# Which engine makes the lower halves: probabilities on GpSimd, outputs and normalised x on VectorE

## The chip, the cores and the metric

The kernel runs on one core of a Trainium2 chip. The metric is the device time of one execution in microseconds, the median of several runs. The engines are called as in the profile: PE (TensorE, matmuls; PEld is its weight loads), DVE (VectorE), ACT (ScalarE), POOL (GpSimd) and SP (SyncE, which issues most DMAs).

## The reference

64 sequences of 128 tokens with 128 features go through a cross-attention layer with 16 heads (context of 120 tokens), and then through a mixture of 8 experts in which each expert picks 32 tokens of each sequence. All arrays are float32. Cut to what matters here:

```
xn = layernorm(x)
q, k, v = split_heads(xn @ Wq.T), split_heads(ctx @ Wk.T), split_heads(ctx @ Wv.T)
w = softmax(q @ k.T * D**-0.5 + bias)
x = x + (w @ v merged over heads) @ Wp.T
x = x + experts(layernorm(x))
```

## The kernel before

The kernel gets near-float32 products out of 16-bit matmuls: a float32 array is split into an upper half (its cast to float16) and a lower half (the array minus the upper half, in float16). A product is then three matmuls: upper by upper, lower by upper, upper by lower. Only the scores are multiplied in float32. So each split costs a cast and a subtraction, and the change is about which engine does these.

The first part, `attention`, is one software pipeline. The loop variable t runs from -1 to 67; I call one value of t a slot. A slot has four steps, g = 0 to 3, one for each group of four heads. Each engine has a program of its own, in a fixed order written out by hand, and the engines meet only through semaphores (`wait_ge`, `then_inc`). In step (t, g):

- PE makes the scores of sequence t-1, group g (line 678), the values of sequence t (lines 663 to 665), the output projection of a group eight steps back (lines 705 to 707), the products of probabilities and values four steps back (lines 721 to 723), and queries and keys of sequence t. At the end of step 2 it turns the normalised x of sequence t+1 (lines 752, 753), for which it waits for both halves, `xn_hi` and `xn_lo`. It makes the scores of a group only after DVE has reduced those of the group before (`neg_ready`, line 674).
- DVE begins each step with the scores (line 520): it adds the bias and finds the row maximum of each head, into `neg` and `negmax`. Then come, among others, the row sums' reciprocal (557), the values' lower half (562), the normalised outputs `o_sb` (570), and at the end of the step the lower half of the probabilities of the group before (597). In step 0 it makes the statistics of the next x (536), in step 1 the normalised x `xn` (542) and `xn2` for the experts (584), in step 2 the lower half of a slice of the expert weights (591).
- ACT takes values and queries and keys out of PSUM (435, 441), makes the upper half of the outputs (449), which sits five steps back (`SPLIT_LAG`), and then the four exponentials of the group (484), once `neg` is there. It keeps two buffers of probabilities, so an exponential waits for the lower half of two groups before (`p_lo_ready`, 482).
- POOL makes the upper half of the probabilities (`upper_parts`, 325) of each group and the lower half of the outputs (`lower_o`, 333), and once a slot, in this order among them: `vpe` and `rstd` (345, 353), the two halves of the context (360, 367), the two halves of the normalised x (374, 377) and a lower half for the experts (386).
- SP sends a group's probabilities and outputs, both halves of each, through one transposing DMA (`turn`, 276) once both lower halves are there, and loads the inputs of later slots between.

After the last sequences, DVE also does the routing of the experts in the drain of this pipeline. Then `experts` runs. Its POOL and DVE lines come up below for what they show: POOL subtracts the lower halves of the hidden units (1302) and of the outputs (1308), DVE multiplies (1344) and compares to make one-hot matrices (1328).

Of the kernel before, what the change touches and what calls it, by code (L numbers as in the profile page):

```python
# [5 lines left out]
ALU = mybir.AluOpType  # L6
# [11 lines left out]
SPLIT_LAG = PV_LAG + 1  # L18
# [61 lines left out]
def attention(nc, v):  # L80
    x, ctx_t, bias, wqkv_t, wp_t, gate_t, ffn_w = (v[n] for n in (
        "x", "ctx_t", "bias", "wqkv_t", "wp_t", "gate_t", "ffn_w"))
    S, B, D, K, HD, H, DH, E = (v[n] for n in ("S", "B", "D", "K", "HD", "H", "DH", "E"))
# [6 lines left out]
    with ExitStack() as ctx:  # L90
        def sb(name, shape, dt):
            return ctx.enter_context(nc.sbuf_tensor(name, shape, dt))
# [7 lines left out]
        sem = v["sem"]  # L100
# [17 lines left out]
        xn = sb("xn", [S, D], F32)  # L118
        xn_hi = sb("xn_hi", [S, D], F16)
        xn_lo = sb("xn_lo", [S, D], F16)  # L120
# [8 lines left out]
        probs = two("probs", [S, GH, K], F32)  # L129
        BLOCKS = 2 * GH + 2 * GP  # L130
        parts = [sb(f"parts{i}", [S, BLOCKS, 128], F16) for i in range(GROUPS)]
        p_parts = [parts[i][:, 0:2 * GH, :].rearrange("p (a b) c -> p a b c", a=2) for i in range(GROUPS)]
# [6 lines left out]
        o_sb = two("o_sb", [S, GH, DH], F32)  # L139
        rsum = sb("rsum", [S, GH], F32)  # L140
        o_parts = [parts[i][:, 2 * GH:, :].rearrange("p (a b) (c d) -> p a (b c) d", a=2, c=2) for i in range(GROUPS)]
# [18 lines left out]
        pool_chain = sem("pool_chain")  # L160
# [2 lines left out]
        xn_ready, xn2_ready = sem("xn_ready"), sem("xn2_ready")  # L163
        xg_ready = sem("xg_ready")
        xT_written, x2T_written = sem("xT_written"), sem("x2T_written")
        xn_parts_ready, xT_ready, x2T_ready = sem("xn_parts_ready"), sem("xT_ready"), sem("x2T_ready")
        qk_written, qk_ready = sem("qk_written"), sem("qk_ready")
        v_written, v_hi_ready, v_lo_ready = sem("v_written"), sem("v_hi_ready"), sem("v_lo_ready")
        scores_written, neg_ready, probs_ready = sem("scores_written"), sem("neg_ready"), sem("probs_ready")
        p_hi_ready, p_lo_ready = sem("p_hi_ready"), sem("p_lo_ready")  # L170
        moved = [sem(f"moved{i}") for i in range(GROUPS)]
        pv_written, o_ready = sem("pv_written"), sem("o_ready")
        o_hi_ready, o_lo_ready = sem("o_hi_ready"), sem("o_lo_ready")
# [21 lines left out]
        def live(b):  # L195

            return not isinstance(b, int) or 0 <= b < B
# [9 lines left out]
        def alone(eng):  # L207

            eng.nop(nofuse=True)
# [11 lines left out]
        def behind(t, g, k):  # L221

            return t - 1 + (g - k) // GROUPS, (g - k) % GROUPS
# [75 lines left out]
        @block.gpsimd  # L299
        def _(pool):  # L300
            pool.memset(ident[:, :], 0.0).then_inc(pool_chain, 1)
            pool.memset(half[:, :], -0.5).then_inc(const_ready, 1)
            pool.memset(vpe[:, :], 1.0).then_inc(const_ready, 1)
            pool.memset(mv[:, :, :], 1.0).then_inc(const_ready, 1)
            for i in range(2):
                pool.memset(v_hi[i][:, :, DH:OW], 1.0).then_inc(const_ready, 1)
            pool.wait_ge(pool_chain, 1)
            pool.affine_select(out=ident[:, :], in_=ident[:, :], compare_op=ALU.not_equal, fill=1.0,
                               base=0, pattern=[[-1, 128]], channel_multiplier=1).then_inc(const_ready, 1)
            pool.iota(iota[:, :], pattern=[[1, 128]], base=0, channel_multiplier=0,  # L310
                      allow_small_or_imprecise_dtypes=True).then_inc(const_ready, 1)
            pool.wait_ge(const_ready, 7)
            pool.tensor_copy(ident_h[:, :], ident[:, :]).then_inc(ident_h_ready, 1)

            def upper_parts(t, g):

                if live(t - 1):
                    n = 4 * (t - 1) + g
                    pool.wait_ge(probs_ready, n + 1)
                    if some(t - 1):  # L320
                        pool.wait_ge(moved[g], 16 * (t - 1))
                    elif g == 0:
                        pool.wait_ge(parts_cleared, GROUPS)
                    alone(pool)
                    pool.tensor_copy(p_parts[g][:, 0, :, 0:K], probs[g % 2][:, :, :]).then_inc(p_hi_ready, 1)  # L325

            def lower_o(t, g):

                b5, g5 = behind(t, g, SPLIT_LAG)
                if live(b5):  # L330
                    n = 4 * b5 + g5
                    pool.wait_ge(o_hi_ready, n + 1)
                    pool.tensor_tensor(o_parts[g5][:, 1, :, :], o_sb[g5 % 2][:, :, :], o_parts[g5][:, 0, :, :],  # L333
                                       ALU.subtract).then_inc(o_lo_ready, 1)

            def slot(t, par):
                c = chain(t)
                i = (par + 1) % 2
                lower_o(t, 0)

                pool.wait_ge(stats_ready, t + 2)
                if some(t + 1):
                    pool.wait_ge(rstd_ready, t + 1)
                alone(pool)
                pool.tensor_scalar(vpe[:, :], mv[:, :, 1], EPS, None, ALU.add).then_inc(vpe_ready, 1)
                pool.wait_ge(vpe_ready, t + 2)
                alone(pool)
                if some(upto(t + 1)):
                    pool.wait_ge(xn_ready, upto(t + 1))
                if some(t - 4):  # L350
                    pool.wait_ge(xn2_ready, t - 4)
                alone(pool)
                pool.tensor_tensor(rstd[:, :], vpe[:, :], half[:, :], ALU.pow).then_inc(rstd_ready, 1)
                if live(t + 1):

                    pool.wait_ge(loaded_ctx, (t + 2) * 16)
                    if some(4 * t):
                        pool.wait_ge(v_written, 4 * t)
                    alone(pool)
                    pool.tensor_copy(ctx_hi[i][:, :], ctx_f[i][:, :]).then_inc(pool_chain, 1)  # L360
                upper_parts(t, 0)
                lower_o(t, 1)
                if live(t + 1):

                    pool.wait_ge(pool_chain, c[0])
                    alone(pool)
                    pool.tensor_tensor(ctx_lo[i][:, :], ctx_f[i][:, :], ctx_hi[i][:, :],
                                       ALU.subtract).then_inc(ctx_ready, 1)

                    pool.wait_ge(xn_ready, t + 2)  # L370
                    if some(t + 1):
                        pool.wait_ge(xT_written, t + 1)
                    alone(pool)
                    pool.tensor_copy(xn_hi[:, :], xn[:, :]).then_inc(pool_chain, 1)
                    pool.wait_ge(pool_chain, c[1])
                    alone(pool)
                    pool.tensor_tensor(xn_lo[:, :], xn[:, :], xn_hi[:, :], ALU.subtract).then_inc(xn_parts_ready, 1)
                upper_parts(t, 1)
                lower_o(t, 2)
                upper_parts(t, 2)  # L380
                lower_o(t, 3)
                if live(t - 4):

                    pool.wait_ge(xg_hi_ready, t - 3)
                    alone(pool)
                    pool.tensor_tensor(xg_lo[:, t - 4, :], xn2[:, :], xg_hi[:, t - 4, :],
                                       ALU.subtract).then_inc(xg_ready, 1)
                upper_parts(t, 3)
                if isinstance(t, int) and t == 0:
                    for k in range(GROUPS):  # L390
                        pool.memset(parts[k][:, :, :], 0.0).then_inc(parts_cleared, 1)
                if isinstance(t, int) and t == 2:
                    columns = ident[:, :].rearrange("p (q j c g) -> p q j c g", q=4, j=4, c=E // 4)
                    for j in range(4):
                        for k in range(E // 4):
                            e = pool.tensor_copy(regroup[:, :, j, :, k], columns[:, :, j, k, :].rearrange("p q g -> p g q"))
                    e.then_inc(regroup_ready, 1)
                    pool.memset(pick[:, B // 4, :, :], 0.0).then_inc(pick_padded, 1)

            def chain(t):  # L400

                hi = 2 * (t + 1) if not isinstance(t, int) else 2 * min(t + 1, B)
                return [1 + hi + (k if live(t + 1) else 0) for k in (1, 2)]

            slots(pool, slot)

# [90 lines left out]
        def _(dve):  # L499
            dve.wait_ge(const_ready, 7)  # L500

            def step(t, par, g):

                n = 4 * (t - 1) + g
# [81 lines left out]
                if g == 2 and live(t):  # L586
# [3 lines left out]
                    alone(dve)  # L590
                    nc.vector.scalar_tensor_tensor(out=ffn_lo[:, at], in0=wst[par][:, :], scalar=WSCALE, in1=ffn_hi[:, at],
                                                   op0=ALU.mult, op1=ALU.subtract).then_inc(ffnw_ready, 1)
                b1, g1 = behind(t, g, 1)
                if live(b1):

                    dve.wait_ge(p_hi_ready, 4 * b1 + g1 + 1)
                    nc.vector.tensor_tensor(p_parts[g1][:, 1, :, 0:K], probs[g1 % 2][:, :, :],  # L597
                                            p_parts[g1][:, 0, :, 0:K], ALU.subtract).then_inc(p_lo_ready, 1)
                if isinstance(t, int) and t == 1 and g == 0:
                    dve.wait_ge(wp_hi_ready, 1)  # L600
                    nc.vector.scalar_tensor_tensor(out=wp_lo[:, :, :], in0=wp_sb[:, :, :], scalar=WSCALE,
# [897 lines left out]
```

## Time and profile before

| what | value |
|---|---|
| median of 3 runs | 1013.92 us (1013.63 to 1016.43) |
| the profiled execution | 1014.1 us, of which the profile's span is 1011.9 us |
| busy, share of the span | PE 96%, PEld 79%, DVE 87%, ACT 82%, POOL 73% |
| granted TensorE clock, mean | 0.987 |
| attention loop | to about 680 us; the experts from about 727 us |
| DMA, mean | 133 GB/s |

The shares are averages over two stages of different kind. In the attention stage PE and DVE are at nine tenths or more in nearly every slice of the profile, ACT near nine, POOL at seven. In the expert stage DVE, ACT and POOL are at five to seven tenths. The times below are counted from the start of the span.

### The profile page before, as it was taken

What the parts mean: (1) busy time and instruction counts of PE and PEld (TensorE: products, weight loads), DVE (VectorE), ACT (ScalarE), POOL (GpSimd) and SP (SyncE); (2) the same over time, 40 slices, a digit from 0 to 9 for tenths busy, and PEclk for the clock granted to TensorE, in tenths of its full rate; (3) what the DMA queues carried; (4) which work ended last, traced back from release to release, by engine and by line L of the source; (5) the groups of instructions that cost most, each with busy time, mean ns of one, the idle gap of its engine ahead of it and who ended that gap; (6) DMA issues with size and microseconds to landing.
All of it is one profiled execution on the core that took longest, in us unless ns stands there. A gap on an engine that the chain in (4) does not pass through costs nothing. (4 is left out here: it accounts for less than half of the span.)

```text
span 1011.9 us, 46451 instructions
## 1 busy us (share of the span) xinstructions
PE 966.9 (96%) x13544; PEld 798.6 (79%) x13544; DVE 879.6 (87%) x3910; ACT 832.9 (82%) x2468; POOL 735.2 (73%) x1154
## 2 busy tenths in 40 slices
PE   5999999999999999999999999996799999999996
PEld 4788888988889898898888988885466766666665
DVE  5999999999999999999999999999866566665555
ACT  5888999999999999999999999994577667676563
POOL 7777777777777777777777777775478767677674
PEclk9999999999999999999999999997799999999999
DMA  3998888988888888888888888887321232221122
GB/s 114 170 160 165 168 173 169 172 171 169 173 169 172 169 170 171 169 172 173 169 172 168 171 174 168 173 165 129 63 45 46 59 74 52 64 63 42 46 60 64
DMA packets 458833, 134.96 MB, mean 133 GB/s; under 512 B 434336, under 2 KB 452768, under 8 KB 458784
## 3 DMA queue, kind: packets, MB, share of 16 engines
q1 hardware_dynamic: 457920, 132.18, 67.0%
q10 hardware_dynamic: 864, 2.16, 0.6%
q8 instruction: 27, 0.44, 0.2%
q14 instruction: 22, 0.18, 0.1%
HBM read 16.58 MB, written 4.19 MB: 21 GB/s over the span
## 5 line engine op out<-in xcount | busy, mean ns | idle before, releaser
L484 ACT ACTIVATE probs<-neg,negmax 128x120 f32<-128x120 f32 x1024 | 320.3, 387 | 50.5 <-DVE negmax L520 50.1
L520 DVE CUSTOM_DVE_ANT_0 neg<-bk_s,bias_sb 128x120 f32<-128x120 f32 x1024 | 226.2, 274 | 4.8 <-PE bk_s L678 2.4
L325 POOL CAST parts<-probs 128x480 f16<-128x480 f32 x256 | 152.3, 595 | 98.9 <-ACT probs L484 98.8
L333 POOL TENSOR_TENSOR parts<-o_sb,parts 128x256 f16<-128x256 f32 x256 | 173.1, 676 | 49.5 <-ACT parts L449 49.4
L1302 POOL TENSOR_TENSOR hid<-hid_f,hid 128x512 f16<-128x512 f32 x127 | 168.5, 1333 | 41.2 <-ACT hid L1250 40.0
L678 PE MATMUL bk_s<-qk 64*128 64x120 f32 x2048 | 181.4, 295 | 7.7 <-issue 3.8
L597 DVE TENSOR_TENSOR parts<-probs,parts 128x480 f16<-128x480 f32 x256 | 171.7, 671 | 0.0
L678 PEld LDWEIGHTS bk_s<-qk 64*128 64x128 f32 x2048 | 135.1, 186 | 29.9 <-issue 9.1
L1344 DVE TENSOR_TENSOR hid_f<-bk_u,silu 128x512 f32<-128x512 f32 x127 | 87.5, 690 | 81.8 <-POOL hid L1302 37.9
L441 ACT COPY qk<-bk_a 128x496 f32<-128x496 f32 x256 | 146.5, 572 | 2.2 <-PE bk_a L665 2.2
L721 PE MATMUL bk_o<-v_hi,w_f 120*128 120x65 f16 x1024 | 121.5, 196 | 3.4 <-DVE o_sb L570 2.1
L723 PE MATMUL bk_o<-v_hi,w_f 120*128 120x65 f16 x1024 | 121.0, 194 | 0.0
L722 PE MATMUL bk_o<-v_lo,w_f 120*128 120x64 f16 x1024 | 120.6, 192 | 0.0
L663 PE MATMUL bk_a<-xT,x_in 128*128 128x128 f16 x512 | 113.2, 221 | 2.5 <-ACT qk L441 2.2
L1250 ACT CAST hid<-hid_f 128x512 f16<-128x512 f32 x127 | 78.4, 617 | 43.3 <-DVE hid_f L1344 42.3
L665 PE MATMUL bk_a<-xT,x_in 128*128 128x128 f16 x512 | 112.2, 219 | 0.0
L449 ACT CAST parts<-o_sb 128x256 f16<-128x256 f32 x256 | 105.7, 413 | 7.9 <-DVE o_sb L570 7.9
L664 PE MATMUL bk_a<-xT,x_in 128*128 128x128 f16 x512 | 112.1, 219 | 0.0
L664 PE MATMUL bk_a<-ctx_hi,x_in 128*128 128x120 f16 x512 | 111.0, 217 | 0.0
L665 PE MATMUL bk_a<-ctx_lo,x_in 128*128 128x120 f16 x512 | 111.0, 217 | 0.0
L663 PE MATMUL bk_a<-ctx_hi,x_in 128*128 128x120 f16 x512 | 110.8, 216 | 0.0
L705 PE MATMUL bk_y<-wp_hi,w_f 128*128 128x128 f16 x512 | 101.3, 223 | 7.0 <-DMA w_f<-parts 6.4
(207 smaller groups left out, 3456.7 us busy)
## 6 DMA issues: line engine op xcount, KB each, us to landing
y_all<-y SPq DMA_DIRECT2D x124, 64.0 KB, 2.0
wst<-ffn_w SPq DMA_DIRECT2D x64, 96.0 KB, 2.5
w_f<-parts SPq DMA_TRANSPOSE x264, 3.7
x_sb<-x SPq DMA_DIRECT2D x64, 64.0 KB, 2.3
out<-x_sb SPq DMA_DIRECT2D x16, 256.0 KB, 2.2
ctx_f<-ctx_t SPq DMA_DIRECT2D x64, 60.0 KB, 2.4
w_f<-wqkv_t ACTq DMA_DIRECT2D x3, 512.0 KB, 4.8
x_in<-wp_t ACTq DMA_DIRECT2D x1, 512.0 KB, 6.3
```

The lines of the kernel that those rows point to most:

```text
L325: pool.tensor_copy(p_parts[g][:, 0, :, 0:K], probs[g % 2][:, :, :]).then_inc(p_hi_ready, 1)
L333: pool.tensor_tensor(o_parts[g5][:, 1, :, :], o_sb[g5 % 2][:, :, :], o_parts[g5][:, 0, :, :], ALU.subtract).then_inc(o_lo_ready, 1)
L441: nc.scalar.copy(qk[pw][:, gw, :], bk_a[:, 0:QK]).then_inc(qk_ready, 1)
L484: e = nc.scalar.activation(probs[g % 2][:, i, :], neg[g % 2][:, i, :], ACT.Exp, bias=negmax[g % 2][:, i:i + 1], scale=-1.0)
L520: r = nc.vector.tensor_tensor_reduce(out=neg[g % 2][:, i, :], in0=bk_s[i % 2][:, (i // 2) * K:(i // 2 + 1) * K], in1=bias_sb[:, :], scale= ...
L597: nc.vector.tensor_tensor(p_parts[g1][:, 1, :, 0:K], probs[g1 % 2][:, :, :], p_parts[g1][:, 0, :, 0:K], ALU.subtract).then_inc(p_lo_ready, 1)
L663: nc.tensor.matmul(out, lh, rh, start=True, stop=False)
L664: nc.tensor.matmul(out, ll, rh, start=False, stop=False)
L665: return nc.tensor.matmul(out, lh, rl, start=False, stop=True)
L678: m = nc.tensor.matmul(bk_s[h][:, j * K:(j + 1) * K], qk[p1][r, g, j * S:(j + 1) * S], qk[p1][r, g, GP * S + j * K:GP * S + (j + 1) * K], ...
L721: nc.tensor.matmul(bk_o[:, i * OW:(i + 1) * OW], ph, v_hi[p2][0:K, h, :], start=True, stop=False)
L1302: nc.gpsimd.tensor_tensor(hid[1][par][:, ic, :], hid_f[ic % 2][:, :], hid[0][par][:, ic, :], ALU.subtract).then_inc(hid_lo_ready, 1)
```

## The change

POOL makes both halves of the probabilities: in `upper_parts`, right behind the cast, it waits for its own cast and subtracts. The function `lower_o` goes, and DVE makes the lower half of the outputs at the end of each step, where it made that of the probabilities. The lower half of the normalised x goes from POOL to DVE, at the end of step 1, with a new semaphore `xn_hi_ready` from POOL's cast. The counts of `pool_chain` are adjusted. Nothing else is altered: same operations, shapes and buffers.

```diff
                     alone(pool)
                     pool.tensor_copy(p_parts[g][:, 0, :, 0:K], probs[g % 2][:, :, :]).then_inc(p_hi_ready, 1)
-
-            def lower_o(t, g):
-                b5, g5 = behind(t, g, SPLIT_LAG)
-                if live(b5):
-                    n = 4 * b5 + g5
-                    pool.wait_ge(o_hi_ready, n + 1)
-                    pool.tensor_tensor(o_parts[g5][:, 1, :, :], o_sb[g5 % 2][:, :, :], o_parts[g5][:, 0, :, :],
-                                       ALU.subtract).then_inc(o_lo_ready, 1)
+                    pool.wait_ge(p_hi_ready, n + 1)
+                    alone(pool)
+                    pool.tensor_tensor(p_parts[g][:, 1, :, 0:K], probs[g % 2][:, :, :],
+                                       p_parts[g][:, 0, :, 0:K], ALU.subtract).then_inc(p_lo_ready, 1)

             def slot(t, par):
-                lower_o(t, 0)
...
                 upper_parts(t, 0)
-                lower_o(t, 1)
...
-                    pool.tensor_copy(xn_hi[:, :], xn[:, :]).then_inc(pool_chain, 1)
-                    pool.wait_ge(pool_chain, c[1])
-                    alone(pool)
-                    pool.tensor_tensor(xn_lo[:, :], xn[:, :], xn_hi[:, :], ALU.subtract).then_inc(xn_parts_ready, 1)
+                    pool.tensor_copy(xn_hi[:, :], xn[:, :]).then_inc(xn_hi_ready, 1)
                 upper_parts(t, 1)
-                lower_o(t, 2)
                 upper_parts(t, 2)
-                lower_o(t, 3)
...
@@ VectorE, end of step(t, par, g)
-                b1, g1 = behind(t, g, 1)
-                if live(b1):
-                    dve.wait_ge(p_hi_ready, 4 * b1 + g1 + 1)
-                    nc.vector.tensor_tensor(p_parts[g1][:, 1, :, 0:K], probs[g1 % 2][:, :, :],
-                                            p_parts[g1][:, 0, :, 0:K], ALU.subtract).then_inc(p_lo_ready, 1)
+                b5, g5 = behind(t, g, SPLIT_LAG)
+                if live(b5):
+                    dve.wait_ge(o_hi_ready, 4 * b5 + g5 + 1)
+                    nc.vector.tensor_tensor(o_parts[g5][:, 1, :, :], o_sb[g5 % 2][:, :, :], o_parts[g5][:, 0, :, :],
+                                            ALU.subtract).then_inc(o_lo_ready, 1)
+                if g == 1 and live(t + 1):
+                    dve.wait_ge(xn_hi_ready, t + 2)
+                    nc.vector.tensor_tensor(xn_lo[:, :], xn[:, :], xn_hi[:, :], ALU.subtract).then_inc(xn_parts_ready, 1)
```

## Rows read from the trace of the kernel before

**Rows 1.** Windows, loop: us; busy PE, PEld, DVE, ACT, POOL (instructions); clock, DMA, GB/s

```profile
300.00:407.50 107.50, 106.11 (x1726) 96.07 (x1727) 107.06 (x571) 100.83 (x336) 82.23 (x155) 1.00 0.88 171
```

**Rows 2.** One source line, 300 to 407 us: ns min/median/max, first and last start

```profile
L377 POOL TENSOR_TENSOR xn_lo<-xn,xn_hi x11: 652/656/659, 301.0 to 406.6; 128x128 f16<-128x128 f32 x11
```

**Rows 3.** Waits, 300 to 407.2 us: total us, times, longest

```profile
POOL parts L325 <- ACT probs L484: 14.3, 20, 0.8
```

**Rows 4.** Timeline of POOL: start us, us, operation [idle before, and releaser]

```profile
300.55 0.29 POOL L374 CAST xn_hi<-xn 128x128 f16<-128x128 f32 x1
300.99 0.66 POOL L377 TENSOR_TENSOR xn_lo<-xn,xn_hi 128x128 f16<-128x128 f32 x1
...
304.56 0.67 POOL L333 TENSOR_TENSOR parts<-o_sb,parts 128x256 f16<-128x256 f32 x1 [0.37 <-ACT parts L449]
...
306.22 0.58 POOL L325 CAST parts<-probs 128x480 f16<-128x480 f32 x1 [0.60 <-ACT probs L484]
...
307.81 0.22 POOL L345 TENSOR_SCALAR vpe<-mv 128x2 f32<-128x2 f32 x1
308.27 0.98 POOL L353 TENSOR_TENSOR rstd<-vpe,half 128x2 f32<-128x2 f32 x1 [0.23 <-POOL vpe L345]
...
309.44 0.58 POOL L325 CAST parts<-probs 128x480 f16<-128x480 f32 x1
...
310.62 0.41 POOL L367 TENSOR_TENSOR ctx_lo<-ctx_f,ctx_hi 128x120 f16<-128x120 f32 x1
310.98 0.29 POOL L374 CAST xn_hi<-xn 128x128 f16<-128x128 f32 x1
```

**Rows 5.** Timeline of DVE, the same stretch

```profile
301.28 0.27 DVE L520 CUSTOM_DVE_ANT_0 neg<-bk_s,bias_sb 128x120 f32<-128x120 f32 x1
...
302.09 0.08 DVE L520 DVE_READ_ACCUMULATOR2_ANT negmax<- 128x1 f32 x1
...
302.82 0.34 DVE L591 SCALAR_TENSOR_TENSOR ffn_lo<-wst,ffn_hi 128x192 f32 x1
303.09 0.64 DVE L597 TENSOR_TENSOR parts<-probs,parts 128x480 f16<-128x480 f32 x1
303.65 0.27 DVE L520 CUSTOM_DVE_ANT_0 neg<-bk_s,bias_sb 128x120 f32<-128x120 f32 x1
...
309.46 0.65 DVE L542 TENSOR_SCALAR xn<-x_sb,mv,rstd 128x128 f32 x1
```

**Rows 6.** Timeline of ACT, the same stretch

```profile
302.20 1.25 ACT L484 ACTIVATE probs<-neg,negmax 128x120 f32<-128x120 f32 x4 [0.41 <-DVE negmax L520]
...
304.07 0.41 ACT L449 CAST parts<-o_sb 128x256 f16<-128x256 f32 x1
...
304.80 1.26 ACT L484 ACTIVATE probs<-neg,negmax 128x120 f32<-128x120 f32 x4
```

**Rows 7.** Source lines of two subtractions on POOL; columns as in rows 2

```profile
L333 POOL TENSOR_TENSOR parts<-o_sb,parts x41: 665/671/681, 299.6 to 405.2; 128x256 f16<-128x256 f32 x41
...
L1308 POOL TENSOR_TENSOR y<-y_f,y x31: 1154/1157/1166, 739.3 to 997.7; 128x512 f16<-128x512 f32 x31
```

**Rows 8.** Timeline of the expert stage, 818 to 822 us, POOL and DVE

```profile
818.27 1.16 POOL L1308 TENSOR_TENSOR y<-y_f,y 128x512 f16<-128x512 f32 x1 [0.93 <-ACT y L1256]
818.41 2.10 DVE L1328 TENSOR_TENSOR hot_t<-iota,pick 128x1024 f16<-128x1024 f32 x1
```

**Rows 9.** Timelines of the expert stage, 731 to 734 us, DVE and POOL

```profile
731.51 1.22 DVE L1328 TENSOR_TENSOR hot_t<-iota,pick 128x1024 f16<-128x1024 f32 x1
...
731.80 1.95 POOL L1302 TENSOR_TENSOR hid<-hid_f,hid 128x512 f16<-128x512 f32 x1 [0.94 <-ACT hid L1250]
```

**Rows 10.** Timeline of PE: start us, us, operation

```profile
302.52 0.71 PE L678 MATMUL bk_s<-qk 64*128 64x120 f32 x8
...
305.29 0.71 PE L678 MATMUL bk_s<-qk 64*128 64x120 f32 x8
```

More of the change, by code:

```diff
@@ L165, in attention @@
         xT_written, x2T_written = sem("xT_written"), sem("x2T_written")
+        xn_hi_ready = sem("xn_hi_ready")
         xn_parts_ready, xT_ready, x2T_ready = sem("xn_parts_ready"), sem("xT_ready"), sem("x2T_ready")
@@ L400, in chain @@
             def chain(t):
-                hi = 2 * (t + 1) if not isinstance(t, int) else 2 * min(t + 1, B)
-                return [1 + hi + (k if live(t + 1) else 0) for k in (1, 2)]
+                hi = t + 1 if not isinstance(t, int) else min(t + 1, B)
+                return [1 + hi + (k if live(t + 1) else 0) for k in (1,)]
             slots(pool, slot)
```

## The prediction

> **What bounds the kernel now.** I read the page first: its slices show the attention loop up to about 680 us, with PE and DVE at nine tenths or more throughout, then the expert stage, which the change does not touch. So the loop is the place, and the stretch from 300 to 407.5 us stands for it. There DVE is busy 107.06 of 107.50 us and PE 106.11, ACT 100.83 and POOL 82.23 [rows 1]. One slot (a value of t, four groups g) lasts (406.6 - 301.0) / 10 = 10.56 us by the recurrence of the line that splits the normalised x [rows 2]. PE and DVE are both full and POOL has about a quarter of its time free, most of it waiting for the exponentials [rows 3]. By busy time alone the change looks right: it gives POOL work and DVE relief. But PE is full too, so freeing DVE can give back at most PE's own idle share, 1.3% of the loop. And POOL's waiting is not spread out: POOL works in a fixed order, and the change puts long work ahead of something that DVE waits for. So the question is the round trip between the engines, for which I read the timelines [rows 4 to 6].
>
> **The prices of the moved pieces.** On DVE a subtraction of two SBUF operands took 0.34 us for 192 columns and 0.64 for 480, and the next instruction started 0.27 and 0.56 us after it [rows 5]. On that line 256 columns cost a step of 0.33 us (duration 0.41) and 128 columns a step of 0.20 (duration 0.27). Per slot DVE gives up 4 x 0.56 and takes 4 x 0.33 + 0.20: it gains 0.72 us. On POOL a two-input subtraction took 0.671 us for 256 columns and 1.157 for 512 [rows 7], 1.90 ns a column, so 480 columns cost about 1.10 us. As bounds I take 0.58, which the one-input cast of the same shape took [rows 4], and 1.16, the row for 512. I keep 1.10, since shape and types are those of the two rows it lies between. POOL gives up 4 x 0.67 + 0.66 and takes 4 x 1.10, and a wait for its own cast ahead of each: 0.15 us, as between the end of xn_hi (300.84) and xn_lo (300.99) [rows 4].
>
> The Trainium skill (GPSIMD Engine Reference, section 4.1, Engine selection) speaks against the move: it puts two-input elementwise work on VectorE, with GpSimd about twice as slow. By it the lower half would be 2 x 0.64 = 1.28 us, and the sum below 60 x 2 x 0.18 = 22 us more, about 1105 us; the rows of POOL itself say 1.10, so I do not use it.
>
> **The new round trip.** After the change POOL's order in a slot is: vpe, rstd, ctx_hi, upper and lower probabilities of group 0, ctx_lo, xn_hi, then the probabilities of groups 1, 2, xg_lo, 3. DVE makes xn_lo at the end of step 1 and waits there for xn_hi. Behind that wait stand the scores' reduction (neg) of group 2 and all DVE work after it; for neg wait ACT's exponentials of group 2, and PE's scores of group 3. Those exponentials lead to POOL's next work, and that to the next xn_hi: a ring, whose length is a lower bound of the slot. Its pieces, all start to start:
> - xn_hi's end to DVE: 0.08 (ACT's 304.07 + 0.41 to POOL's 304.56) [rows 4, 6].
> - xn_lo: 0.20.
> - neg of group 2 to the first exponential: 301.28 to 302.20, 0.92 [rows 5, 6].
> - exponentials of group 2 to those of group 3: 2.60. ACT does them in order with its copies between, and nothing between was idle [rows 6].
> - exponentials of group 3 to POOL's cast: 304.80 to 306.22, 1.42 [rows 4, 6].
> - cast and lower half of group 3: 0.58 + 0.15 + 1.10 - 0.05 = 1.78; successive POOL instructions overlap by 0.05, as ctx_lo's end (310.62 + 0.41 = 311.03) and the next start (310.98) show [rows 4].
> - vpe, rstd and ctx_hi: 307.81 to 309.44, 1.63 [rows 4].
> - cast and lower half of group 0: 1.78.
> - ctx_lo 0.36 and xn_hi 0.29: 0.65 [rows 4].
>
> The sum is 11.06 us against 10.56 now. Today the ring is shorter by the two lower halves with their waits, and the lower half that DVE makes follows a group later, where nobody in this ring waits for it.
>
> **The collisions.** The expert stage shows what POOL and DVE do to one another when both work on two SBUF operands. DVE's one_hot alone took 1.22 us and the POOL subtraction that began inside it 1.95 instead of 1.16; it ended 1.02 after DVE's end (732.73 to 733.75) [rows 9]. Where POOL began first, DVE's op took 2.10 and ended 1.08 after POOL's end (819.43 to 820.51) [rows 8]. POOL's own op was not lengthened there. So whoever begins second waits for the other's whole instruction and then needs its duration less 0.14. The cast makes DVE wait too: the tensor_scalar that began 0.02 after a cast of the probabilities lasted 0.65, to just behind the cast's end [rows 4, 5]. After the change POOL works nearly all the time, so DVE's new two-operand subtractions will meet it. On the ring that is:
> - xn_lo starts 0.08 after zero (the end of xn_hi) while POOL's cast of group 1, queued behind xn_hi, runs from -0.05 to 0.53. xn_lo ends at 0.53 + 0.13, the next DVE instruction starts at 0.59 instead of 0.28: 0.31.
> - o_lo of step 0 falls into POOL's lower half of group 3, ends 0.27 after it, and vpe (0.22) behind it 0.08 later, 0.35 instead of 0.17: 0.18.
> - o_lo of step 1 falls behind ctx_lo, ends 0.27 after it, and xn_hi 0.15 later, 0.42 instead of 0.24: 0.18.
>
> That is 0.67 us and a slot of 11.73. Each collision lies between 0 (the other engine happens to be idle) and about 0.41, the whole of o_lo; I take them as placed, because on the ring POOL is never idle where they fall. The Trainium skill (SBUF — State Buffer, section Terms) calls the port pair of these two engines exclusive, held for a full instruction, the loser blocked. By that rule the sum is the one with collisions, 1083 us, and without it 1043; rows 8 and 9 agree with it.
>
> **What else moves.** The transposing DMAs wait in SP's queue for both lower halves. POOL makes a group's lower probabilities directly behind its upper ones, where DVE made them one group later, so SP has them no later; o_lo comes at the end of DVE's step, where the lower probabilities came. ACT's exponentials wait for the lower half of two groups before, which ends over 1 us earlier on the ring. DVE's new wait for the upper half of the outputs (o_hi) costs nothing: ACT made it at 304.07 to 304.48 [rows 6], over a microsecond before the end of that DVE step. PE needs no more than 2.77 us from one scores matmul to the next (302.52 to 305.29) [rows 10] and waits in the ring for neg of group 2. These cost nothing as long as the ring is the longest. In the drain DVE gives up nine lower probabilities and takes five extra o_lo besides: 8 x 0.23 + 0.56 - 5 x 0.33, about 1 us gained, as DVE sets that stretch.
>
> **The sum.** Slots 1 to 62 have both the lower probabilities and a next x. I count 60, as slack at the start absorbs the first two: 60 x (11.73 - 10.56) = 70 us, less 1. On the profiled execution's 1014.1 us (span 1011.9) that is 1083; the median of the runs, 1013.92, is 0.02% from it.
>
> **The rivals.**
> - The ring without collisions: 60 x 0.50 = 30 us, less 1: 1043. For it: each collision's place is worked out, and a shift of half a microsecond moves it off the ring. Against: POOL is hardly ever idle.
> - No change: the wait for xn_hi is hidden, PE remains the bound, 1014. It decides at a ring of 10.56, which would need 0.5 us less than the rows give even without collisions.
> - Faster: POOL subtracts 480 columns at the pace of the cast, 0.58 [rows 4]. The ring is then 11.06 - 2 x 0.52 = 10.02, DVE's wait at xn_hi vanishes, and what DVE gives up shows. PE stays, so at most its idle 1.3% of 64 x 10.56 = 676 us comes back, 9 us: 1005. The point from which it decides is a lower half of about 0.85 us, without collisions. Against: the two-input rows on both sides [rows 7].
> - Dearer: 1.16 for each lower half (+0.12) and the last two collisions at 0.30 each (+0.24): a slot of 12.09, 1105.
>
> **How the numbers follow.** Forecast (1065 to 1100) 0.55; ring without or with some collisions (1035 to 1065) 0.23; dearer 0.07; no change 0.07; faster 0.08. The likeliest gives 1083. The range from 1035 to 1106 takes in the first three and leaves about 0.17 out. A measurement of this kernel can tell about 0.3%: faster 0.08, same 0.07, slower 0.85.
>
> **What would show it.** In the changed profile: slots of 11.1 to 11.8 us; DVE idle ahead of xn_lo, released by POOL's xn_hi, once a slot, 0.3 to 1 us; PE waiting about 1 us a slot, near the scores of group 3, for neg; POOL's lower halves at 1.1 us; o_lo well over 0.41 us in many cases and xn_lo near 0.6. If lower halves take under 0.85 us, or DVE shows no wait for xn_hi, the forecast is wrong. If the waits are there but the two-operand lines keep their free durations, only the collisions are wrong. If the expert stage after the loop changes its length, something is at work that I have not seen.

## The result, and the profile of the changed kernel

The changed kernel takes 1071.45 us (median of 4 runs, 1070.98 to 1072.31) where the kernel before took 1014.04 beside it (1013.63 to 1016.43): a ratio of 1.0556, with a 95% interval of 1.0543 to 1.057. The forecast was 1083, the range 1035 to 1106. The profiled execution has a span of 1069.1 us (before: 1011.9).

All of the loss lies in the attention loop. One source line of the expert stage, in the kernel before and then in the changed one, with its first and last start: the stage begins 58.0 us later, and takes the same 261 us from its first to its last start (the difference in the last starts is 57.5).

```profile
L1105 PEld LDWEIGHTS bk_y<-ffn_hi,hid x496: 97/98/153, 734.1 to 995.4; 128*128 128x128 f16 x166
```

```profile
L1097 PEld LDWEIGHTS bk_y<-ffn_hi,hid x496: 97/98/153, 792.1 to 1052.9; 128*128 128x128 f16 x166
```

The same window of the loop as in [rows 1], now of the changed kernel: only POOL is busier than before, by 5.6 us; PE, DVE, ACT and DMA all do less in the same time. No engine is full any more.

```profile
300.00:407.50 107.50, 100.07 (x1578) 88.92 (x1576) 99.87 (x530) 91.61 (x307) 87.80 (x132) 1.00 0.80 156
```

The slot, from the line that makes `xn_hi` (between 300 and 412 us), is (405.4 - 301.7) / 9 = 11.52 us, against 10.56 in [rows 2]. With the 60 slots of the prediction, 60 x 0.96 = 58 us: the whole loss. The second and third lines are the new work on DVE, `xn_lo` and (grouped by line) `o_lo`, the fourth is `xn2`, which did not move (its buffer shows as xn).

```profile
L368 POOL CAST xn_hi<-xn x10: 485/490/492, 301.7 to 405.4; 128x128 f16<-128x128 f32 x10
...
L590 DVE TENSOR_TENSOR xn_lo<-xn,xn_hi x10: 637/639/641, 302.2 to 405.9; 128x128 f16<-128x128 f32 x10
...
L586 DVE TENSOR_TENSOR parts<-o_sb,parts x39: 400/413/656, 301.4 to 410.5; 128x256 f16<-128x256 f32 x39
...
L573 DVE TENSOR_SCALAR xn<-x_sb,mv,rstd x10: 592/858/1121, 300.9 to 404.0; 128x128 f32 x10
```

The timeline of POOL over one slot (start, duration, operation), from one `xn_hi` to the next:

```profile
301.68 0.49 POOL L368 CAST xn_hi<-xn 128x128 f16<-128x128 f32 x1
302.12 0.58 POOL L326 CAST parts<-probs 128x480 f16<-128x480 f32 x1
...
307.71 0.58 POOL L326 CAST parts<-probs 128x480 f16<-128x480 f32 x1 [0.16 <-ACT probs L473]
308.44 1.11 POOL L329 TENSOR_TENSOR parts<-probs,parts 128x480 f16<-128x480 f32 x1
309.50 0.45 POOL L340 TENSOR_SCALAR vpe<-mv 128x2 f32<-128x2 f32 x1
310.19 0.72 POOL L348 TENSOR_TENSOR rstd<-vpe,half 128x2 f32<-128x2 f32 x1 [0.23 <-POOL vpe L340]
310.86 0.28 POOL L355 CAST ctx_hi<-ctx_f 128x120 f16<-128x120 f32 x1
311.10 0.64 POOL L326 CAST parts<-probs 128x480 f16<-128x480 f32 x1
311.88 1.10 POOL L329 TENSOR_TENSOR parts<-probs,parts 128x480 f16<-128x480 f32 x1
312.94 0.42 POOL L361 TENSOR_TENSOR ctx_lo<-ctx_f,ctx_hi 128x120 f16<-128x120 f32 x1
313.30 0.49 POOL L368 CAST xn_hi<-xn 128x128 f16<-128x128 f32 x1
313.74 0.58 POOL L326 CAST parts<-probs 128x480 f16<-128x480 f32 x1
```

DVE in the same slot, and at the end of it:

```profile
302.20 0.64 DVE L590 TENSOR_TENSOR xn_lo<-xn,xn_hi 128x128 f16<-128x128 f32 x1 [0.18 <-POOL xn_hi L368]
302.76 0.27 DVE L509 CUSTOM_DVE_ANT_0 neg<-bk_s,bias_sb 128x120 f32<-128x120 f32 x1
...
311.94 1.12 DVE L573 TENSOR_SCALAR xn<-x_sb,mv,rstd 128x128 f32 x1
312.98 0.65 DVE L586 TENSOR_TENSOR parts<-o_sb,parts 128x256 f16<-128x256 f32 x1
313.82 0.64 DVE L590 TENSOR_TENSOR xn_lo<-xn,xn_hi 128x128 f16<-128x128 f32 x1 [0.18 <-POOL xn_hi L368]
```

ACT's exponentials of groups 2 and 3:

```profile
303.69 1.25 ACT L473 ACTIVATE probs<-neg,negmax 128x120 f32<-128x120 f32 x4 [1.16 <-DVE negmax L509]
...
306.29 1.26 ACT L473 ACTIVATE probs<-neg,negmax 128x120 f32<-128x120 f32 x4
```

These rows give every piece of the ring. The second measured column is the next slot, read in the same way; in it `vpe` took 0.22.

| piece of the ring, us | predicted | 301.68 to 313.30 | 313.30 to 324.72 |
|---|---|---|---|
| xn_hi, with o_lo in its way | 0.47 | 0.49 | 0.49 |
| its end to the exponentials of group 2 (xn_lo, neg) | 1.51 | 1.52 | 1.51 |
| those to the exponentials of group 3 | 2.60 | 2.60 | 2.60 |
| those to POOL's cast | 1.42 | 1.42 | 1.42 |
| cast and lower half of group 3 | 1.78 | 1.79 | 1.80 |
| vpe, rstd, ctx_hi, with o_lo in their way | 1.81 | 1.60 | 1.46 |
| cast and lower half of group 0 | 1.78 | 1.84 | 1.78 |
| ctx_lo to xn_hi | 0.36 | 0.36 | 0.36 |
| slot | 11.73 | 11.62 | 11.42 |

There are two surprises. DVE's idle time ahead of `xn_lo` is only 0.18 us. And just before it `xn2` took 1.12 instead of the 0.36 of the kernel before:

```profile
L584 DVE TENSOR_SCALAR xn<-x_sb,mv,rstd x11: 354/358/365, 300.3 to 405.9; 128x128 f32 x11
```

It started 0.06 after POOL's lower half of group 0 and ended at 313.06, 0.08 after that half. Then `o_lo` (0.65) started 0.04 after `ctx_lo`, `xn_hi` waited for `o_lo`, and `xn_lo` for the cast of group 1. DVE was held four times in a row by POOL or by what POOL held, once a slot, and only 0.18 us of that shows as a wait.

The waits between 300 and 412 us (total us, times, longest) show where the loss surfaces: ACT waits for neg 15.4 us where it waited 6.6 before, in the same window.

```profile
ACT probs L473 <- DVE negmax L509: 15.4, 14, 1.7
POOL parts L326 <- ACT probs L473: 13.2, 20, 1.2
...
PE bk_s L670 <- DVE negmax L509: 5.3, 10, 0.6
...
DVE xn_lo L590 <- POOL xn_hi L368: 1.8, 10, 0.2
```

### The profile page after: what moved, and what is told of

The parts are those of the page before. It is cut to its first block and busy times, and to the rows that moved or that the text cites. A ratio compares the mean times of both kernels' runs of the same rounds, so it can differ in the third digit from the quotient of the medians.

```text
span 1069.1 us, 46469 instructions
## 1 busy us (share of the span) xinstructions
PE 983.8 (92%) x13544; PEld 805.0 (75%) x13544; DVE 886.8 (83%) x3974; ACT 832.2 (78%) x2468; POOL 814.9 (76%) x1090
## 5 line engine op out<-in xcount | busy, mean ns | idle before, releaser
L329 POOL TENSOR_TENSOR parts<-probs,parts 128x480 f16<-128x480 f32 x256 | 281.4, 1099 | 37.4 <-POOL parts L326 1.5
L586 DVE TENSOR_TENSOR parts<-o_sb,parts 128x256 f16<-128x256 f32 x256 | 121.1, 473 | 0.0
```

The costliest lines, as they stand in the source:

```text
L329: pool.tensor_tensor(p_parts[g][:, 1, :, 0:K], probs[g % 2][:, :, :], p_parts[g][:, 0, :, 0:K], ALU.subtract).then_inc(p_lo_ready, 1)
L586: nc.vector.tensor_tensor(o_parts[g5][:, 1, :, :], o_sb[g5 % 2][:, :, :], o_parts[g5][:, 0, :, :], ALU.subtract).then_inc(o_lo_ready, 1)
```

## Experiments

The prediction's reason is theory A: a ring whose link between POOL and DVE is DVE's wait for `xn_hi`, ahead of the scores' reduction of group 2. The rivals are named in the expectations; D is a theory that I formed after the first four runs. By a meeting I mean that an instruction of DVE or POOL is held while one of the other engine runs, as in [rows 8] and [rows 9]. The kernel before took 1015.77, 1015.32 and 1014.77 us (medians) beside the first four kernels, the second four and the last four. All diffs shown are against the changed kernel.

### Each moved part alone

e1 swaps only probabilities and outputs; POOL keeps `xn_lo`, with no wait on DVE:

```diff
-                    pool.tensor_copy(xn_hi[:, :], xn[:, :]).then_inc(xn_hi_ready, 1)
+                    pool.tensor_copy(xn_hi[:, :], xn[:, :]).then_inc(pool_chain, 1)
+                    pool.wait_ge(pool_chain, c[1])
+                    alone(pool)
+                    pool.tensor_tensor(xn_lo[:, :], xn[:, :], xn_hi[:, :], ALU.subtract).then_inc(xn_parts_ready, 1)
...
-                if g == 1 and live(t + 1):
-                    dve.wait_ge(xn_hi_ready, t + 2)
-                    nc.vector.tensor_tensor(xn_lo[:, :], xn[:, :], xn_hi[:, :], ALU.subtract).then_inc(xn_parts_ready, 1)
```

> GpSimd makes both halves of the probabilities and also, as in the kernel before, both halves of the normalised x; VectorE makes the lower half of the outputs. VectorE then has no wait for xn_hi. Theory A (the ring through VectorE's wait for xn_hi sets the slot): the ring is opened, what is left of it through PE's turning of x is under 10.5 us, PE is the bound again: 1010 to 1022 us. Rival B (GpSimd simply has too much work per slot): GpSimd has 0.4 to 0.6 us a slot more than in the changed kernel, so 1071 us or more. Rival C (meetings of VectorE and GpSimd on two-operand work are the loss by themselves): only the one at xn_lo goes, 0.36 us a slot, 1049 us.

Measured: 1071.57, ratio 1.0543 (1.0519 to 1.0568). With no semaphore left in A's link the loss is whole, so A's wait is not needed for a loss of this size. C missed too. The time is what B expected, and this run does not speak against B, though POOL still waited 9.0 us for exponentials between 300 and 412 us; e2 and e6 below do. The timeline shows what holds DVE in place of the semaphore: L582 is the lower half of the experts' weight slice, 1.25 where [rows 5] have 0.34; L575 is `xn2`, L588 `o_lo`. Each began just after a POOL instruction and ended just behind it.

```profile
302.30 1.10 POOL L328 TENSOR_TENSOR parts<-probs,parts 128x480 f16<-128x480 f32 x1
302.37 1.25 DVE L582 SCALAR_TENSOR_TENSOR ffn_lo<-wst,ffn_hi 128x192 f32 x1
...
310.82 1.10 POOL L328 TENSOR_TENSOR parts<-probs,parts 128x480 f16<-128x480 f32 x1
310.88 1.12 DVE L575 TENSOR_SCALAR xn<-x_sb,mv,rstd 128x128 f32 x1
311.88 0.42 POOL L360 TENSOR_TENSOR ctx_lo<-ctx_f,ctx_hi 128x120 f16<-128x120 f32 x1
311.92 0.65 DVE L588 TENSOR_TENSOR parts<-o_sb,parts 128x256 f16<-128x256 f32 x1
```

That e1 and the changed kernel agree within 0.1 us I take for a coincidence: the held instructions are partly others, and DVE is busy 106.02 of 107.50 us in e1, nearly full, with the waiting inside its instructions.

e2 does the other part alone: `xn_lo` on DVE, the rest as before.

> Only the lower half of the normalised x moves to VectorE; the other halves stay as in the kernel before. Theory A: the ring has about 10.3 to 10.6 us with the short outputs' halves in it, so the wait itself costs little, but VectorE was full and gets 0.2 to 0.56 us a slot more: 1026 to 1049 us. Rival B (GpSimd's sum of work): GpSimd has less to do than before, 1014 us or less. Rival C: one meeting at xn_lo, 0.36 us a slot, 1036 us.

Measured: 1048.70, 1.0329 (1.0309 to 1.0349). Inside A's span and outside those of the others. Against B: POOL is busy 75.60 us of the window, less than the 82.23 of [rows 1], and 33 us are lost all the same. DVE shows no wait for `xn_hi` here either: `xn_lo` (0.67) is held by the cast of group 1, and that cast took 1.02 instead of 0.58, held by the lower half of the probabilities on DVE. The parts don't add: 56 us and 33, and 57 together.

### Moving one end of the link

e3 keeps all that moved and puts `xn_lo` half a step later on DVE, behind neg of group 2:

```diff
                     r.then_inc(neg_ready, 1)
+                if g == 2 and live(t + 1):
+                    dve.wait_ge(xn_hi_ready, t + 2)
+                    nc.vector.tensor_tensor(xn_lo[:, :], xn[:, :], xn_hi[:, :], ALU.subtract).then_inc(xn_parts_ready, 1)
...
-                if g == 1 and live(t + 1):
-                    dve.wait_ge(xn_hi_ready, t + 2)
-                    nc.vector.tensor_tensor(xn_lo[:, :], xn[:, :], xn_hi[:, :], ALU.subtract).then_inc(xn_parts_ready, 1)
```

> The changed kernel with one line moved: VectorE makes xn_lo not at the end of step 1 but in step 2, behind the reduction of the scores (neg). Same work on every engine. Theory A: neg and the exponentials of group 2 no longer stand behind the wait for xn_hi; the ring then goes through PE's turning of x and the scores of group 3, about 10.1 us with its meetings, under PE's own 10.5: 1008 to 1022 us. Rival B (GpSimd's work): unchanged, 1071 us. Rival C (meetings): unchanged, about 1071 us.

Measured: 1023.48, 1.0078 (1.006 to 1.0097): 48 of the 57 us are back, 1.5 us outside A's span. In its window POOL is busy 93.35, PE 104.89. So it is the place of `xn_lo` in DVE's order that costs, not the amount of work on POOL; B and C, which expected no change, fall as they stood. DVE around neg of group 2:

```profile
304.86 0.65 DVE L589 TENSOR_TENSOR parts<-o_sb,parts 128x256 f16<-128x256 f32 x1
305.43 0.27 DVE L509 CUSTOM_DVE_ANT_0 neg<-bk_s,bias_sb 128x120 f32<-128x120 f32 x1
...
306.24 0.28 DVE L516 TENSOR_TENSOR xn_lo<-xn,xn_hi 128x128 f16<-128x128 f32 x1
```

From `o_lo` to neg it takes 0.57 us where the changed kernel took 1.40 (312.98 to 314.38): 0.83 less, 50 us in 60 slots. `xn2` (0.59 and 1.12 us in turn) and `o_lo` (0.65) are held as before, so with these two meetings alone ahead of neg 8 us remain. Whether they make up the 8 us is open.

e4 moves the other end: POOL makes `xn_hi` between cast and lower half of group 0, so that it is ready long before DVE asks.

```diff
-            def upper_parts(t, g):
+            def upper_parts(t, g, between=None):
...
                     pool.tensor_copy(p_parts[g][:, 0, :, 0:K], probs[g % 2][:, :, :]).then_inc(p_hi_ready, 1)
+                    if between:
+                        between()
                     pool.wait_ge(p_hi_ready, n + 1)
...
+                def upper_x():
+                    pool.wait_ge(xn_ready, t + 2)
...
+                    pool.tensor_copy(xn_hi[:, :], xn[:, :]).then_inc(xn_hi_ready, 1)
...
-                upper_parts(t, 0)
+                upper_parts(t, 0, upper_x if live(t + 1) else None)
```

> The changed kernel with one piece moved on GpSimd: the upper half of the normalised x is made between the cast and the subtraction of group 0's probabilities, not behind the subtraction and ctx_lo. Same work on every engine. Theory A: the ring loses the subtraction with its wait and ctx_lo, 1.05 + 0.15 + 0.36 = 1.56 us of 11.5, and falls under PE's 10.5: 1008 to 1022 us. Rivals B and C: the same work and as many meetings, about 1071 us.

Measured: 1067.36, 1.052 (1.0492 to 1.0548). Missed by 45 us. The wait is gone, and the time is nearly that of the changed kernel. Its timeline, POOL and DVE:

```profile
309.26 1.18 DVE L578 TENSOR_SCALAR xn<-x_sb,mv,rstd 128x128 f32 x1
309.26 1.09 POOL L331 TENSOR_TENSOR parts<-probs,parts 128x480 f16<-128x480 f32 x1
310.32 0.41 POOL L372 TENSOR_TENSOR ctx_lo<-ctx_f,ctx_hi 128x120 f16<-128x120 f32 x1
310.36 0.65 DVE L591 TENSOR_TENSOR parts<-o_sb,parts 128x256 f16<-128x256 f32 x1
310.68 0.78 POOL L326 CAST parts<-probs 128x480 f16<-128x480 f32 x1
310.93 0.67 DVE L595 TENSOR_TENSOR xn_lo<-xn,xn_hi 128x128 f16<-128x128 f32 x1
```

`xn2`, `o_lo` and `xn_lo` follow POOL's lower half, `ctx_lo` and cast one for one, with no semaphore between them. That is theory D: two links in parallel tie DVE to the same stretch of POOL, the semaphore of `xn_hi` and the meetings at SBUF, and taking one leaves the other.

### Is there a ring at all?

e5 makes only half of the columns of the lower half in groups 0 and 3, which lie on the ring; e6 the same in groups 1 and 2, which don't. Both take the same work off POOL.

```diff
+                    m = GH // 2 if g in (0, 3) else GH
+                    pool.tensor_tensor(p_parts[g][:, 1, 0:m, 0:K], probs[g % 2][:, 0:m, :],
+                                       p_parts[g][:, 0, 0:m, 0:K], ALU.subtract).then_inc(p_lo_ready, 1)
```

> The changed kernel, but GpSimd subtracts only the first two heads of four (240 columns of 480) in groups 0 and 3, so half of these lower halves are left out. Both lie on the ring (group 3 before vpe, group 0 before xn_hi): the ring theory, with or without the shared port, expects 2 x 0.46 = 0.92 us a slot less, back to what PE allows: 1012 to 1024 us. The rival that GpSimd's sum of work sets the slot expects the same from this run as from the next one, about 1043 us each.

Measured: 1025.72, 1.0103 (1.0074 to 1.0132): 46 of the 57 us are back, 1.7 us outside the span. The last 10 us are open; `rstd` took 0.94 us there, where it took 0.72 in the changed kernel.

> The same cut in groups 1 and 2 (half of their lower halves of the probabilities is left out), as much work less on GpSimd as in the run before. Behind group 1 GpSimd waits for the exponentials of group 2 in any case, and behind group 2 for those of group 3. The ring theories expect almost nothing: 1062 to 1071 us. The rival of GpSimd's sum expects about 1043 us.

Measured: 1071.37, 1.0552 (1.0522 to 1.0583): nothing is gained, within 0.4 us of the span. So POOL's lower halves of groups 0 and 3 lie on a ring, those of groups 1 and 2 do not, and the amount of POOL's work is not what counts. In e6 the time saved turns into waiting of POOL (13.2 us in the changed kernel):

```profile
POOL parts L326 <- ACT probs L474: 24.6, 20, 1.6
```

### Taking the meetings away

```diff
+                    nc.vector.tensor_copy(o_parts[g5][:, 1, :, :].rearrange("p a b -> p (a b)")[:, 0:GH * DH - 1],
+                                          o_sb[g5 % 2][:, :, :].rearrange("p a b -> p (a b)")[:, 0:GH * DH - 1]
+                                          ).then_inc(o_lo_ready, 1)
...
+                    nc.vector.tensor_copy(xn_lo[:, 0:D - 1], xn[:, 0:D - 1]).then_inc(xn_parts_ready, 1)
```

```profile
299.69 0.41 POOL L363 TENSOR_TENSOR ctx_lo<-ctx_f,ctx_hi 128x120 f16<-128x120 f32 x1
299.74 0.52 DVE L588 CAST parts<-o_sb 128x255 f16<-128x255 f32 x1
...
302.74 0.28 DVE L588 CAST parts<-o_sb 128x255 f16<-128x255 f32 x1
```

The same edit with the early `xn_hi` of e4 is e10, and fails in the same way: 1060.62, 1.0447 (1.0416 to 1.0477), with `xn_lo` still at 0.60 us.

> The same three VectorE instructions on one operand with odd widths, in the kernel with the early xn_hi (between cast and subtraction of group 0 on GpSimd), which by itself gained only 4 us. Theory D says that there the port had taken the semaphore's place: VectorE's xn2, o_lo and xn_lo each waited behind a GpSimd instruction, 1.18, 0.65 and 0.67 us instead of about 0.3 to 0.4. With semaphore and port both out of the way PE is the bound: 1008 to 1022 us. If neither is the cause, it stays near 1067 us.

e9 replaces the three by maxima over one element, which read one operand (the line of `o_lo`; the other two are alike):

```diff
+                    nc.vector.tensor_reduce(o_parts[g5][:, 1, :, :].rearrange("p a b -> p (a b)"),
+                                            o_sb[g5 % 2][:, :, :].rearrange("p a (b c) -> p (a b) c", c=1),
+                                            axis=AX, op=ALU.max).then_inc(o_lo_ready, 1)
```

> The changed kernel, but VectorE makes o_lo, xn_lo and xn2 as maxima over one element each, in one pass with one operand at one column a cycle, so that GpSimd and VectorE should no longer wait for one another on them; the arithmetic of these three is left out. All semaphores stay. If that holds, o_lo always takes about 0.41 us and xn_lo 0.27, and the ring loses 0.36 at xn_lo, 0.20 at xn_hi and 0.12 at vpe: theory D 1071 - 61 x 0.68 = 1030 us, between 1022 and 1040; the wait for xn_hi by itself then costs the rest over 1014. If only the semaphore counts: 1066 to 1071 us. If these instructions still wait for GpSimd, the run tells nothing on it.

Measured: 1032.28, 1.0168 (1.0141 to 1.0195). That is inside D's span. Here the premise holds: all 41 `o_lo` take 399 to 414 ns, `xn_lo` 0.29, `xn2` 0.27 (0.36 when free before, so up to 0.09 us a slot, some 5 us, may be the shorter instruction), and POOL's `xn_hi` 290. And now the semaphore, which hardly showed in the changed kernel, is the link: DVE idles 0.62 us a slot ahead of `xn_lo`.

```profile
L588 DVE TENSOR_REDUCE parts<-o_sb x41: 399/407/414, 301.2 to 410.1; 128x256 f16<-128x256 f32 x41
```

```profile
L594 DVE TENSOR_REDUCE xn_lo<-xn x10: 285/286/288, 310.1 to 408.0; 128x128 f16<-128x128 f32 x10
its engine sat idle before it (us, times) until:
  POOL xn_hi L368: 6.2, 10
```

e11 takes both links away, the meetings as in e9 and the semaphore as in e4:

> The same three one-operand instructions in the kernel with the early xn_hi, so neither the semaphore nor the shared port holds VectorE at the end of step 1. Theory D: PE is the bound again, 1008 to 1022 us. If something else holds VectorE there, it stays above 1040 us.

Measured: 1013.17, 0.998 (0.9953 to 1.0006), inside D's span. The whole loss is gone, though POOL makes all of its new lower halves and is busy 90.22 of 107.50 us; PE is at 105.97, as good as the 106.11 of [rows 1]. That is 54 us less than e4, far more than the 5 us that the shorter `xn2` could give. So the four kernels form a square:

| | `xn2`, `o_lo`, `xn_lo` meet POOL | these three do not |
|---|---|---|
| DVE waits for xn_hi | 1071.45 | 1032.28 (e9) |
| xn_hi is early | 1067.36 (e4) | 1013.17 (e11) |

### Can the meetings be avoided in a full kernel?

e12 spreads them: `xn2` goes right behind the normalised x in step 1, and `o_lo` of step 1 and `xn_lo` behind neg in step 2. e13 adds the early `xn_hi`.

```diff
+                if g == 2:
+                    lower_o(t, 1)
+                if g == 2 and live(t + 1):
+                    dve.wait_ge(xn_hi_ready, t + 2)
+                    nc.vector.tensor_tensor(xn_lo[:, :], xn[:, :], xn_hi[:, :], ALU.subtract).then_inc(xn_parts_ready, 1)
...
-                if live(b5):
...
+                if g != 1:
+                    lower_o(t, g)
```

> A full kernel made from the changed one by reordering VectorE alone: xn2 stands directly behind xn, and o_lo of step 1 and xn_lo stand in step 2 behind neg. Nothing that GpSimd can hold up is then left between xn and neg of group 2. Theory D: where the late xn_lo alone gave 1023, neg of group 2 no longer stands behind the two meetings of xn2 and o_lo (1.12 and 0.65 us in one slot of two): 0.2 us a slot less, 1009 to 1016 us, about the kernel before. If the meetings only move on to delay neg of group 3, it stays at 1020 to 1026 us.

Measured: 1047 and 1050 us in two executions and 1078 to 1083 in four more; the median of the six is 1079.26. The ratio of 1.0327 (1.0298 to 1.0356) is of the two, and the profile of the one of 1047; with the other four the ratio would only be larger. Failed, and outside both spans of the expectation: the meetings were moved on, not removed. In the profile the experts' slice (L592) now starts inside the lower half of group 1, `o_lo` of step 2 (L495) behind the cast of group 2 that follows, and neg of group 3, with ACT's exponentials, comes that much later:

```profile
304.98 1.10 POOL L329 TENSOR_TENSOR parts<-probs,parts 128x480 f16<-128x480 f32 x1
...
305.63 0.66 DVE L592 SCALAR_TENSOR_TENSOR ffn_lo<-wst,ffn_hi 128x192 f32 x1
...
306.02 0.72 POOL L326 CAST parts<-probs 128x480 f16<-128x480 f32 x1
306.21 0.80 DVE L495 TENSOR_TENSOR parts<-o_sb,parts 128x256 f16<-128x256 f32 x1
...
307.86 0.97 ACT L473 ACTIVATE probs<-neg,negmax 128x120 f32<-128x120 f32 x3 [1.09 <-DVE negmax L516]
```

Why the other four took longer is open; no profile is of them.

> The same with the early xn_hi on GpSimd too, so that xn_lo never waits for its upper half. Theory D: 1007 to 1016 us, at most 3 us from the run before; no theory expects it below 1004, which is the kernel before without PE's idle time.

Measured: 1037.96, 1.0219 (1.0198 to 1.0241), 22 us above the span; it fails in the same way, with the slice at 0.65 and the `o_lo` behind it at 0.80. I found no full kernel with POOL's new work that reaches the one before; e3 comes nearest.

## Why the prediction was right, and where it was not

**What bounds the kernel, and the sign.** Right. Freeing DVE brought nothing, PE fell from 106.11 to 100.07 busy us, and POOL's order set the slot. That a ring bounds it, and that POOL's work of groups 0 and 3 counts while that of 1 and 2 does not, is shown by e5 and e6, up to the 10 us that e5 did not bring back.

**The prices.** The lower half of 480 columns was put at 1.10 us between two rows of POOL, and took 1099 ns on average of 256. 1.28 (twice DVE's time) was off, as were the 1.16 of the dearer rival and the pace of the cast of the faster one. `o_lo` alone took 0.40 to 0.42, as priced.

**The size.** 12 us too high, nearly all from one term: `vpe`, `rstd` and `ctx_hi`, which I put at 1.63 from [rows 4] plus 0.18 for `o_lo` ahead of `vpe`; they took 1.60 and 1.46 in turn. The row's `rstd` of 0.98 (308.27 to 309.25) had itself been held by a DVE subtraction of the kernel before:

```profile
308.02 0.64 DVE L597 TENSOR_TENSOR parts<-probs,parts 128x480 f16<-128x480 f32 x1
```

In the changed kernel `rstd` took 0.72 in most slots, and the meeting with `vpe` came only in every other one (0.45 and 0.22 us). With 1.53, the mean of the two, for 1.81 the slot is 11.45, against 11.52 measured. In e9, where `o_lo` does not meet POOL, the three steps took 1.41 and 1.36 in turn; with 1.39 for 1.63 the ring without collisions is 10.82, and e9 has a slot of (408.0 - 310.1) / 9 = 10.88.

**The mechanism.** Half of it missed, although the sum came out. The step that failed is "DVE makes xn_lo at the end of step 1 and waits there for xn_hi" as the one link of the ring. I expected 0.3 to 1 us of idle time there; it was 0.18, and e4, which removes the wait, regains 4 us of 57. I had the collisions of `o_lo` and `xn_lo` as surcharges on that link. They are with `xn2` a second link, which alone costs nearly as much (e4, 52 us over the kernel before), where the semaphore alone costs 17 (e9): `xn2` behind the lower half of group 0, `o_lo` behind `ctx_lo`, `xn_hi` behind `o_lo`, `xn_lo` behind the cast. `xn2` was nowhere in the prediction, because it is not moved and has one operand; but [rows 5] had the sign, a tensor_scalar of 0.65 beside a cast. The square takes the three away together. e3, with `xn2` and `o_lo` still held ahead of neg and `xn_lo` out of the way, lost only 8 us, so most of the loss passes through `xn_lo`; how it divides beyond that is open. That the sum came out was in part luck: the working did not have the second link, and the two happen to be about equally long, as I read it because `xn_hi` and `xn_lo` meet `o_lo` and the cast at the same place under either.

The Trainium skill (SBUF — State Buffer, section Who interferes with whom) counts casts and tensor_scalar in a two-port mode among the instructions that contend with GpSimd, beside those with two SBUF inputs, and says that a reduction on trn2 never does. The runs agree: `xn2` 1.12 for 0.36, the cast of 255 columns 0.52 for 0.28, the reductions 0.40 to 0.41 throughout. By that section `xn2` belonged in the list of collisions from the start.

**The rest.** PE waited for neg ahead of scores, 5.3 us in 10 slots by the waits above, so 0.5 a slot and not 1. `xn_lo` took 0.64 where I expected near 0.6. `o_lo` was held in about one of four, its mean 471 ns, fewer cases than I had expected. The expert stage kept its length.

## What to carry to other kernels

In a pipeline whose engines run fixed orders, a quarter of idle time on one engine is no room if the new work lies between an input and an output of a ring: list the ring piece by piece, start to start, before adding to it, and halve the work on and off it to see. Between VectorE and GpSimd count two kinds of links, semaphores and meetings at SBUF; the second hides as longer busy time, so compare each line's minimum with its mean, and take away both to learn what one costs. Take an instruction's price from rows where nothing met it, and look at what was already there and now starts beside the new work, not only at what is moved.

## What I had not expected of the hardware

- A cast of 255 float32 columns to float16 on VectorE took 0.28 us, where a reduction of 256 took 0.41: the odd width of 255 in and out did not bring the cast to the reduction's pace, nor keep it from meeting GpSimd. The Trainium skill (VectorE: DVE Perf Modes, section Mode 2×_2P — use both read ports for one tensor) admits to this mode of two results a cycle outermost counts that are odd and equal in source and destination; the two durations agree.
- An instruction of 0.36 us (`xn2`) costs 1.12 when it starts 0.06 us after a subtraction of 1.10 on the other engine, and no wait is shown for it.
- GpSimd's power of 128 x 2 elements (`rstd`) takes 0.72 us, more than its cast of 480 columns (0.58).
